# Another timetable for the late key and value groups of a causal attention kernel on eight cores

## The chip, the cores and the metric

The kernel runs as one program on the 8 cores of one Trainium2 chip. Each core has a matrix engine (TensorE, PE in the rows), a vector engine (VectorE, DVE), a scalar engine (ScalarE, ACT), GpSimd (POOL) and a queue engine (SyncE, SP), which run their own instruction streams in order and wait for one another through semaphores. The metric is the device time of the slowest core in microseconds; lower is better. Cores share no data while they run: each has its own 1024 of the 8192 rows of the sequence, spread in pieces of 16 rows so that the causal work is even.

## The reference

One layer of a network on x [8192, 4096], first attention, then a feed-forward part with two of eight experts:

```python
n = layernorm(x)
q = (n @ wq) as 32 heads of 128;  k = n @ wk;  v = n @ wv      # one key and one value head for all
u = softmax(causal(q k^T / sqrt(128)));  x = x + (u v) @ wo
n = layernorm(x)
logits = n @ W_router.T;  w = the two largest of softmax(logits), scaled to sum 1
x = x + n @ W_base.T + b_base + 2 * sum_e w_e (n @ lora_A[e].T) @ lora_B[e].T
```

What matters here is the middle: every core needs keys and values of the whole sequence, normalised, before its scores and weighted sums.

## The kernel before

The work of a core has three stages, one after the other. In the first, its own rows are normalised and transposed and give the queries, while the keys and values of the first 8 of 16 groups of 512 positions are made beside them (the early groups). In the second the attention runs, and the last 8 groups, 8 to 15, are made beside it (the late groups). In the third the output projection and the feed-forward part run as 128 units of 32 matmuls (L603).

The attention is a loop over 1056 batches, and the number of a batch is a **tick**. There are 64 entries e of 16 query rows by 32 heads; entry e has key tiles 0 to e, two to a batch, so entries grow from 1 batch to 32. Each engine runs its own loop over the ticks. TensorE in tick b: `scores(b)` (L518, a matmul of 128x512 for each of two key tiles, and L521 for a mask at an entry's first and last tile), which needs the exponential of b-2 to have left the same double bank `big`; `weighted(b-2)` (L532, two matmuls with the value tiles); the sums of the denominators that are due (L544); and then `late_part(b)`. ScalarE in tick b: one exponential of 128x1024 (L711) into a ring of 8 buffers `uring`, then its `late_part(b)`. VectorE adds the exponentials in groups of three batches (L914, L918, L923) and pairs of groups (L940) for the denominators, inverts them (L949, L951) and normalises the result of an entry (L957, L961). In which tick each of these is due stands in the tables that `sum_ticks` makes; a group of three is added in the tick of its last batch, and so waits for that exponential.

`late_part(tick)` of each engine turns the tick into a group g and an offset o in a window of WINDOW ticks, the first of which begins at tick WINDOW_0, and does what is due at that offset. For one group this is, in order:

- squares (VectorE, L838, eight parts of 128x2048) and column sums of the values and of their squares (TensorE `stat_part`, L366 and L368, a burst of eight matmuls for each part that has 32 columns of weights each);
- the mean (TensorE `mean`, L381; ScalarE copies at L658 and L662), the mean square (L393) and the variance (VectorE L843, L845), and one over the deviation (ScalarE `inverse_std`, L666 and L668);
- 32 key matmuls (L486, one for each chunk of 128 features), VectorE `keys` (L854, L856), 32 value matmuls (L496), VectorE `values` (L865, L869), four transposes (L403) and ScalarE's copy into KV (L672).

All late sums of a group use one bank, `kvb`, so these steps follow one another. The activations come as quarters of a group through a ring of six buffers `xl`, which GpSimd's queue fills (`load_late`, L1110; the weights of keys and values by one transfer of L1142); a quarter's buffer comes free with the value matmuls on it (p_vq).

The order of the work is written out by hand: it is the code order in these loops and the offsets in `late_part`.

## Time and profile before

| | us |
|---|---|
| median of 3 executions | 2897.58 (2894.28 to 2899.46) |
| the profiled execution, slowest core (7): span | 2888.6 |
| what lies around the span, by the median | 9.0 |
| spans of the eight cores | 2876.5 to 2888.6 |
| attention, first exponential to the start of the last, core 7 | 651.9 to 1935.5 |
| TensorE busy | 2735.7 |
| VectorE busy | 1574.5 |
| ScalarE busy | 1447.5 |

The span runs from a core's first to its last instruction; the device time of an execution is longer by what lies around it. All times in rows are counted from the span's start. The busy time of TensorE counts its pipelined matmuls by a modelled end, so that the rate of matmuls is better read from their starts than from their mean length. PEclk is the granted clock of TensorE, 1.00 for the upper of its two levels (2.4 GHz). An exponential starts once a tick, so the time from one start to another over the number of ticks between them is the length of a tick there. With the windows of the kernel before, group g has its squares and column sums in the offsets 1 to 33, its keys in 46 to 69 and its values in 75 to 98 of the 112 ticks from tick 24 + 112(g - 8).

### The profile page before, as it was taken

The numbers are of one execution on the slowest core, as the hardware profiler recorded it, in microseconds if no ns is written. First come the engines' busy times: TensorE is split into PE (matmuls) and PEld (weight loads), VectorE is DVE, ScalarE is ACT, GpSimd is POOL, SyncE is SP. The second block draws the span as 40 slices with busy tenths as digits, with TensorE's granted clock in tenths as the row PEclk, the third lists the DMA queues.
The fourth block names the chain that finished last, engine by engine and source line by source line (L and its number), as shares of the span: only waits on it lengthen the run. The fifth ranks groups of instructions, "written<-read, shape, count | busy, mean of one in ns | idle before, by whom it ended". The sixth has DMA issues, their size and how long they took to land.

```text
span 2888.6 us, 43204 instructions; the slowest of 8 cores (2876.5 to 2888.6 us)
## 1 busy us (share of the span) xinstructions
PE 2735.7 (95%) x13204; PEld 1191.9 (41%) x13204; DVE 1574.5 (55%) x2666; ACT 1447.5 (50%) x1578; POOL 126.4 (4%) x245
## 2 busy tenths in 40 slices
PE   3999999997999999999999999999999998999999
PEld 2444444442333333434343434334444454544444
DVE  6666667747777777676767676761211232312121
ACT  6433334426888888989898989980000032100000
POOL 0000000000000000000000001000010000011000
PEclk8999999999999999999999999999999999999999
DMA  9877666646030302122130103309767769388832
GB/s 268 143 121 126 117 117 117 115 81 117 1 59 1 59 6 54 19 41 37 23 55 5 30 1 54 64 18 187 182 142 161 168 178 223 112 153 178 179 94 71
DMA packets 77037, 280.11 MB, mean 97 GB/s; under 512 B 8720, under 2 KB 9104, under 8 KB 62864
## 3 DMA queue, kind: packets, MB, share of 16 engines
q0 software_dynamic: 33616, 176.24, 35.8%
q1 hardware_dynamic: 38592, 84.33, 9.8%
q10 hardware_dynamic: 4608, 16.78, 2.0%
q8 instruction: 116, 1.90, 0.3%
q14 instruction: 105, 0.86, 0.1%
HBM read 417.89 MB, written 33.55 MB: 156 GB/s over the span
## 4 chain that ended last, share of the span: by engine, by line
PE 70%; ACT 10%; DVE 9%; DMA 6%; issue 5%; DVEq 0%; ACTq 0%; SPq 0%; POOL 0%; POOLq 0%
PE big L603 28%; PE big L438 13%; PE big L518 10%; PE bank L532 8%; ACT uring L711 8%; DMA xres<-xown 2%; DVE tsum L914 2%; DMA qr<-xown 2%; PE big L415 2%; PE bank L417 2%; DVE tsum L918 2%; PE bank L486 2%; PE bank L496 1%; DMA wq<-wqh 1%; PE bank L544 1%
## 5 line engine op out<-in xcount | busy, mean ns | idle before, releaser
L711 ACT ACTIVATE uring<-big,shift 128x1024 bf16<-128x1024 f32 (+1 forms) x1056 | 1113.8, 1100 | 153.4 <-PE big L518 119.9
L518 PE MATMUL big<-qr,KV 128*128 128x512 bf16 x2080 | 632.9, 379 | 36.3 <-ACT uring L711 28.8
L532 PE MATMUL bank<-uring,KV 128*128 128x512 bf16 x2080 | 622.5, 380 | 7.2 <-DVE qr L961 6.6
L603 PE MATMUL big<-xnT,qr 128*128 128x512 bf16 x2816 | 616.6, 379 | 0.9 <-DVE xsum L1065 0.9
L438 PE MATMUL big<-xnT,wq 128*128 128x512 bf16 x2048 | 457.2, 382 | 10.7 <-DVE xnT L808 5.8
L603 PEld LDWEIGHTS big<-xnT,qr 128*128 128x128 bf16 x2816 | 274.6, 98 | 329.1 <-issue 1.6
L1065 DVE TENSOR_TENSOR xsum<-big,xres 128x512 f32<-128x512 f32 x128 | 88.5, 691 | 544.4 <-DMA xres<-xown 206.4
L914 DVE TENSOR_TENSOR tsum<-uring 128x1024 bf16<-128x1024 bf16 x341 | 234.8, 689 | 217.9 <-ACT uring L711 215.2
L518 PEld LDWEIGHTS big<-qr,KV 128*128 128x128 bf16 x2080 | 172.0, 97 | 387.9 <-issue 291.9
L532 PEld LDWEIGHTS bank<-uring,KV 128*128 128x128 bf16 x2080 | 202.1, 97 | 256.9 <-issue 14.6
L438 PEld LDWEIGHTS big<-xnT,wq 128*128 128x128 bf16 x2048 | 200.2, 98 | 252.9 <-issue 21.0
L603 PE MATMUL big<-KV,qr 128*128 128x512 bf16 x1280 | 281.4, 380 | 0.0
L918 DVE TENSOR_TENSOR tsum<-tsum,uring 128x1024 bf16<-128x1024 bf16 x320 | 221.5, 692 | 34.4 <-DVE tsum L914 1.4
L832 DVE TENSOR_TENSOR masks<-masks,kwork 128x512 f32<-128x512 f32 x240 | 166.2, 692 | 114.1 <-ACT kwork L652 114.1
L743 ACT ACTIVATE lnvn<-mvn,epst 128x1 f32<-128x1 f32 x8 | 2.4, 297 | 373.9 <-DVE negmu L1076 373.4
L603 PEld LDWEIGHTS big<-KV,qr 128*128 128x128 bf16 x1280 | 125.2, 98 | 150.4 <-issue 1.1
L923 DVE TENSOR_TENSOR red<-tsum 128x512 bf16<-128x512 bf16 x331 | 140.7, 425 | 34.4
L652 ACT ACTIVATE kwork<-qr 128x512 f32<-128x512 bf16 x128 | 80.6, 630 | 127.6 <-DVE masks L832 92.8
L652 ACT ACTIVATE kwork<-xe 128x512 f32<-128x512 bf16 x128 | 80.7, 631 | 100.6 <-DVE masks L832 100.6
L544 PE MATMUL bank<-red,ones 128*128 128x512 bf16 x204 | 77.5, 380 | 14.4 <-DVE red L940 10.7
L642 ACT CAST qr<-big 128x512 bf16<-128x512 f32 x64 | 37.1, 579 | 106.2 <-PE big L438 106.2
L486 PE MATMUL bank<-xnT 128*128 128x512 bf16 x256 | 86.6, 379 | 1.8 <-DVE kwork L845 1.8
(129 smaller groups left out, 1818.7 us busy)
## 6 DMA issues: line engine op xcount, KB each, us to landing
wq<-wqh POOLq DMA_DIRECT2D x32, 1024.0 KB, 10.8
xnT<-xt POOLq DMA_DIRECT2D x32, 1024.0 KB, 8.8
xnT<-woh POOLq DMA_DIRECT2D x48, 512.0 KB, 22.7
xnT<-wbh POOLq DMA_DIRECT2D x40, 512.0 KB, 25.3
qr<-xown SPq DMA_DIRECT2D x8, 2048.0 KB, 21.4
qr<-xt POOLq DMA_DIRECT2D x16, 1024.0 KB, 9.5
xe<-xt POOLq DMA_DIRECT2D x16, 1024.0 KB, 10.0
xres<-xown SPq DMA_DIRECT2D x64, 256.0 KB, 8.5
```

Source lines behind the costliest of these rows:

```text
L438: ins = t.matmul(qps[hid % 2], wq[ot % 2][:, c * 128:(c + 1) * 128], xnT[:, c * 1024 + hh * 512:c * 1024 + (hh + 1) * 512], start=(c == 0) ...
L486: ins = t.matmul(kvb, wkv_late(c, 0), xl[jq % 6][:, (c % 8) * 512:(c % 8 + 1) * 512], start=(c == 0), stop=(c == NCHUNK - 1))
L518: ins = t.matmul(to, key_tile(j), qr[:, 4096 + e * 512:4096 + (e + 1) * 512], start=True, stop=not masks)
L532: ins = t.matmul(ppv[e % 2], value_tile(j), u_t(b, 1, i), start=(j == 0), stop=(j == e))
L544: t.matmul(den, ones[:], red[last % NRED][:], start=(k == SUMS_BY[e]), stop=(k == SUMS_BY[e + 1] - 1)).then_inc(p_den, 1)
L603: ins = t.matmul(yps[n % NB], raw3[:, tt, c * 128:(c + 1) * 128], ws[s % 3][:, c * 512:(c + 1) * 512], start=(c == 0), stop=(c == 31 and s ...
L652: s.activation(sqf, xe[j % 2][:, r * 512:(r + 1) * 512], AF.Square, bias=0.0, scale=1.0).then_inc(a_sqf, 1)
L711: s.activation(u_t(b, len(tiles)), big[b % 2][:, 0:n], AF.Exp, bias=shift[:], scale=SCALE).then_inc(a_exp, 1)
L832: v.tensor_tensor(kC if last else accs, accs, sqf, OP.add).then_inc(d_as, 1)
L914: v.tensor_tensor(tsum[:], u_t(b0, 2), u_t(b0 + 1, 2), OP.add).then_inc(d_t, 1)
L918: v.tensor_tensor(tsum[:], tsum[:], u_t(b0 + 2, 2), OP.add).then_inc(d_t, 1)
L923: v.tensor_tensor(to[:], x[:, 0:512], x[:, 512:1024], OP.add).then_inc(d_red, 1)
```

## The change

The windows grow from 112 to 117 ticks, and the first begins at tick 12, not 24. The key and value matmuls come one in each tick over 32 ticks (offsets 43 to 74 and 77 to 108), where before 32 of them were spread over 24 ticks, two in every third (offsets 46 to 69 and 75 to 98). The other steps get new offsets, now in tables. VectorE runs its late work of a tick ahead of that tick's inversions and sums, not behind them. The wait of the scores for a late group moves from the first batch of an entry to the batch that reads the group's first tile. GpSimd's queue loads the first two late quarters ahead of the late weights.

```diff
-WINDOW = 112
-WINDOW_0 = 24
+WINDOW = 117
+WINDOW_0 = 12
+SQUARES_AT = {1 + 4 * part: part for part in range(8)}
+STAT_AT = {4 + 4 * part: part for part in range(8)}
+STAT_COPY_AT, MEAN_AT, MEAN_COPY_AT, MEAN_SQUARE_AT, VARIANCE_AT = 33, 35, 36, 38, 40
+KEY_AT = {43 + c: c for c in range(NCHUNK)}
+INVERSE_AT, SCALED_MEAN_AT, KEYS_AT = 44, 47, 75
+VALUE_AT = {77 + c: c for c in range(NCHUNK)}
+VALUES_AT, TRANSPOSES_AT, VALUE_COPY_AT = 109, 112, 113
...
@@ TensorE, late_part @@
-                    if 5 <= o < 37 and (o - 5) % 4 == 0:
-                        part = (o - 5) // 4
+                    if o in STAT_AT:
+                        part = STAT_AT[o]
...
-                    if o == 37:
+                    if o == MEAN_AT:
                         mean(g)
-                    if o == 41:
+                    if o == MEAN_SQUARE_AT:
                         mean_square(g)
-                    for c in range(NCHUNK):
-                        if o != 46 + c * 3 // 4:
-                            continue
+                    if o in KEY_AT:
+                        c = KEY_AT[o]
...
-                    for c in range(NCHUNK):
-                        if o != 75 + c * 3 // 4:
-                            continue
+                    if o in VALUE_AT:
+                        c = VALUE_AT[o]
...
-                    if o == 104:
+                    if o == TRANSPOSES_AT:
                         value_transposes(g)
@@ TensorE, scores @@
-                    if b == FIRST_BATCH[e] and e % 4 == 0:
+                    if e % 4 == 0 and e in tiles:
                         t.wait_ge(d_k, e // 4 + 1)
                         t.wait_ge(a_vt, e // 4 + 1)
@@ ScalarE, late_part @@
-                    if o == 34:
+                    if o == STAT_COPY_AT:
                         copy_stats(g)
-                    if o == 39:
+                    if o == MEAN_COPY_AT:
                         copy_mean(g)
-                    if o == 47:
+                    if o == INVERSE_AT:
                         inverse_std(g)
-                    if o == 106:
+                    if o == VALUE_COPY_AT:
                         copy_values(g)
@@ VectorE, late_part @@
-                    if o == 42:
+                    if o == VARIANCE_AT:
                         variance(g)
-                    if o == 51:
+                    if o == SCALED_MEAN_AT:
                         scaled_mean(g)
-                    if o == 70:
+                    if o == KEYS_AT:
                         keys(g)
-                    if o == 99:
+                    if o == VALUES_AT:
                         values(g)
@@ VectorE, the loop over ticks @@
                 for b in range(INV_TICK[-1][1] + 1):
+                    if b < NBATCH:
+                        late_part(b)
                     while normalised < NENT and INV_TICK[normalised][0] <= b:
...
                     while groups_done < len(GROUPS) and ADD_TICK[groups_done] <= b:
                         add_group(groups_done)
                         groups_done += 1
-                    if b < NBATCH:
-                        late_part(b)
@@ GpSimd @@
                 g.wait_ge(p_q, 64)
+                load_late(0)
+                load_late(1)
                 g.dma_start(xnT[:, 24576:32768], wkvh).then_inc(c_wkvl, 16)
-                for jq in range(4 * (NGROUP - NEARLY)):
+                for jq in range(2, 4 * (NGROUP - NEARLY)):
                     load_late(jq)
```

On TensorE, in the value matmuls of a late group (L496, in the kernel after L506; scores are L518 and L528, weighted sums L532 and L542, the denominators' sums L544 and L554). Before:

```order
L518 MATMUL big<-qr,KV 128x512 x2
L532 MATMUL bank<-uring,KV 128x512 x2
L496 MATMUL bank<-xnT 128x512
L518 MATMUL big<-qr,KV 128x512 x2
L532 MATMUL bank<-uring,KV 128x512 x2
L496 MATMUL bank<-xnT 128x512
L518 MATMUL big<-qr,KV 128x512 x2
L532 MATMUL bank<-uring,KV 128x512 x2
L496 MATMUL bank<-xnT 128x512 x2
```

After:

```order
L528 MATMUL big<-qr,KV 128x512 x2
L542 MATMUL bank<-uring,KV 128x512 x2
L554 MATMUL bank<-red,ones 128x512
L506 MATMUL bank<-xnT 128x512
L528 MATMUL big<-qr,KV 128x512 x2
L542 MATMUL bank<-uring,KV 128x512 x2
L506 MATMUL bank<-xnT 128x512
L528 MATMUL big<-qr,KV 128x512 x2
L542 MATMUL bank<-uring,KV 128x512 x2
L506 MATMUL bank<-xnT 128x512
```

Each tick now holds one value matmul, where every third held two; the keys (L486, after L497) change in the same way.

On VectorE, the last ten steps to the first squares of group 9 (L838, after L848; the other lines of after are those of before plus 10). Before:

```order
L949 STREAM_TRANSPOSE sinv<-bank 128x512
L951 RECIPROCAL inv<-sinv 128x16
L957 STREAM_TRANSPOSE sinv<-inv 128x512
L961 TENSOR_TENSOR qr<-bank,sinv 128x32x16
L914 TENSOR_TENSOR tsum<-uring 128x1024
L918 TENSOR_TENSOR tsum<-tsum,uring 128x1024
L923 TENSOR_TENSOR red<-tsum 128x512
L940 TENSOR_TENSOR red<-red 128x512
L838 TENSOR_TENSOR kwork<-xnT 128x2048
```

After:

```order
L971 TENSOR_TENSOR qr<-bank,sinv 128x32x16
L924 TENSOR_TENSOR tsum<-uring 128x1024
L928 TENSOR_TENSOR tsum<-tsum,uring 128x1024
L933 TENSOR_TENSOR red<-tsum 128x512
L950 TENSOR_TENSOR red<-red 128x512
L924 TENSOR_TENSOR tsum<-uring 128x1024
L928 TENSOR_TENSOR tsum<-tsum,uring 128x1024
L933 TENSOR_TENSOR red<-tsum 128x512
L848 TENSOR_TENSOR kwork<-xnT 128x2048
```

These squares stood behind a normalisation and the sums of the same tick, and stand one group of sums further from a normalisation now.

On VectorE, the keys of group 15 (L854 and L856, after L864 and L866). Before:

```order
L940 TENSOR_TENSOR red<-red 128x512
L914 TENSOR_TENSOR tsum<-uring 128x1024
L918 TENSOR_TENSOR tsum<-tsum,uring 128x1024
L923 TENSOR_TENSOR red<-tsum 128x512
L854 TENSOR_TENSOR kwork<-bank,kwork 128x512
L856 SCALAR_TENSOR_TENSOR KV<-kwork,negS 128x512
```

After:

```order
L959 STREAM_TRANSPOSE sinv<-bank 128x512
L961 RECIPROCAL inv<-sinv 128x16
L967 STREAM_TRANSPOSE sinv<-inv 128x512
L971 TENSOR_TENSOR qr<-bank,sinv 128x32x16
L924 TENSOR_TENSOR tsum<-uring 128x1024
L928 TENSOR_TENSOR tsum<-tsum,uring 128x1024
L933 TENSOR_TENSOR red<-tsum 128x512
L950 TENSOR_TENSOR red<-red 128x512
L864 TENSOR_TENSOR kwork<-bank,kwork 128x512
L866 SCALAR_TENSOR_TENSOR KV<-kwork,negS 128x512
```

A normalisation and a second step of sums stand directly ahead of the keys of this group now.

## Rows read from the trace of the kernel before

**Rows 1.** The page's head: span, busy time and share of each engine.

```profile
span 2888.6 us, 43204 instructions; the slowest of 8 cores (2876.5 to 2888.6 us)
PE 2735.7 (95%) x13204; PEld 1191.9 (41%) x13204; DVE 1574.5 (55%) x2666; ACT 1447.5 (50%) x1578; POOL 126.4 (4%) x245
```

**Rows 2.** Chain that ended last, whole span: shares by engine.

```profile
PE 70%; ACT 10%; DVE 9%; DMA 6%; issue 5%; DVEq 0%; ACTq 0%; SPq 0%; POOL 0%; POOLq 0%
```

**Rows 3.** Instruction groups, 650 to 1936 us: busy us, mean ns | idle before, releasers.

```profile
L711 ACT ACTIVATE uring<-big,shift 128x1024 bf16<-128x1024 f32 x1024 | 1093.4, 1113 | 147.7 <-PE big L518 119.9 <-PE bank L532 9.4 <-PE big L521 9.2
...
L838 DVE TENSOR_TENSOR kwork<-xnT 128x2048 bf16<-128x2048 bf16 x64 | 78.1, 1220 | 2.1 <-DVE red L923 1.0 <-DVE red L910 0.7
...
L854 DVE TENSOR_TENSOR kwork<-bank,kwork 128x512 f32<-128x512 f32 x8 | 5.5, 686 | 0.0
```

**Rows 4.** Stretches of core 7: us, busy (instructions), clock, DMA share, GB/s.

```profile
1793.10:1935.50 142.40, 138.25 (x571) 47.32 (x571) 97.95 (x174) 139.76 (x137) 0.00 (x0) 1.00 0.28 47
...
1345.10:1373.98 28.88, 28.88 (x135) 12.98 (x133) 18.36 (x33) 26.16 (x25) 1.68 (x4) 1.00 0.57 107
...
1316.02:1339.94 23.92, 23.90 (x112) 10.60 (x109) 15.77 (x29) 21.30 (x21) 0.00 (x0) 1.00 0.00 1
```

**Rows 5.** Chain in the value matmuls of group 12, 1340 to 1380 us, by line.

```profile
by line: PE big L518 38.9%; PE bank L532 36.1%; PE bank L496 17.3%; PE bank L544 3.2%; ACT uring L711 2.3%; PE big L521 2.2%; issue 0.6%; ACTq L707 0.0%; ACTq L709 0.0%; ACTq L710 0.0%
```

**Rows 6.** Timeline of TensorE in value matmuls of group 13: start, us, engine, line.

```profile
1492.71 0.59 PE L518 MATMUL big<-qr,KV 128*128 128x512 bf16 x2
1493.14 0.59 PE L532 MATMUL bank<-uring,KV 128*128 128x512 bf16 x2
1493.58 0.38 PE L496 MATMUL bank<-xnT 128*128 128x512 bf16 x1
1493.79 0.59 PE L518 MATMUL big<-qr,KV 128*128 128x512 bf16 x2
...
1497.46 0.59 PE L518 MATMUL big<-qr,KV 128*128 128x512 bf16 x2
```

**Rows 7.** Waits, 650 to 1936 us: us in total, times, longest.

```profile
PE bank L366 <- DVE kwork L838: 23.2, 18, 2.2
...
ACT uring L711 <- DVE red L923: 6.7, 23, 0.6
...
PE bank L486 <- DVE kwork L845: 1.8, 3, 0.7
...
PE bank L403 <- DVE vT L869: 1.1, 1, 1.1
```

**Rows 8.** Timeline of VectorE ahead of a square of group 13.

```profile
1414.85 0.69 DVE L961 TENSOR_TENSOR qr<-bank,sinv 128x512 bf16<-128x512 f32 x1 [0.17 <-DVE sinv L957]
1415.46 0.68 DVE L914 TENSOR_TENSOR tsum<-uring 128x1024 bf16<-128x1024 bf16 x1
...
1417.04 0.42 DVE L923 TENSOR_TENSOR red<-tsum 128x512 bf16<-128x512 bf16 x1
1417.57 0.42 DVE L940 TENSOR_TENSOR red<-red 128x512 bf16<-128x512 bf16 x1
1417.91 1.22 DVE L838 TENSOR_TENSOR kwork<-xnT 128x2048 bf16<-128x2048 bf16 x1
```

**Rows 9.** Timeline of TensorE at the same place.

```profile
1416.83 0.59 PE L532 MATMUL bank<-uring,KV 128*128 128x512 bf16 x2
1419.28 0.38 PE L366 MATMUL bank<-xnT,ones 128*32 128x512 bf16 x1 [1.85 <-DVE kwork L838]
```

**Rows 10.** Stretches of core 7 at ticks 12 to 24 and 24 to 45.

```profile
673.40:693.60 20.20, 15.14 (x55) 5.38 (x53) 14.88 (x29) 12.49 (x13) 0.00 (x0) 0.87 1.02 170
693.60:724.30 30.70, 24.94 (x126) 8.98 (x124) 27.16 (x45) 21.66 (x22) 0.00 (x0) 0.97 0.27 54
```

**Rows 11.** GpSimd's issues at the start of the attention, and landings.

```profile
650.40 0.53 POOL L1142 DMA_DIRECT2D xnT<-wkvh  x1 [29.04 <-PE big L438]
650.92 3.18 POOL L1110 DMA_DIRECT2D xnT<-xt  x6
```

**Rows 12.** DMA issues, 648 to 705 us: size each, median us to landing.

```profile
xnT<-xt POOLq DMA_DIRECT2D x6, 1024.0 KB, 37.2
xnT<-wkvh POOLq DMA_DIRECT2D x1, 2048.0 KB, 16.7
```

More of the change, by code:

```diff
@@ L94, with late_tick @@
 ADD_TICK, DEN_TICK, INV_TICK = sum_ticks()
-WINDOW = 112
-WINDOW_0 = 24
+WINDOW = 117
[7 more added lines that the diff above has]
+VALUES_AT, TRANSPOSES_AT, VALUE_COPY_AT = 109, 112, 113
+def late_tick(tick):
+    return NEARLY + (tick - WINDOW_0) // WINDOW, (tick - WINDOW_0) % WINDOW
 HALVES = [(0, 0), (1, 0), (0, 1), (1, 1)] + [(ot, hh) for ot in range(2, 32) for hh in range(2)]
@@ L463, in late_part @@
                 def late_part(tick):
-                    g, o = NEARLY + (tick - WINDOW_0) // WINDOW, (tick - WINDOW_0) % WINDOW
+                    g, o = late_tick(tick)
                     if not NEARLY <= g < NGROUP:
                         return
-                    if 5 <= o < 37 and (o - 5) % 4 == 0:
-                        part = (o - 5) // 4
+                    if o in STAT_AT:
+                        part = STAT_AT[o]
                         jq = 4 * (g - NEARLY) + part // 2
@@ L714, in late_part @@
                 def late_part(tick):
-                    g, o = NEARLY + (tick - WINDOW_0) // WINDOW, (tick - WINDOW_0) % WINDOW
+                    g, o = late_tick(tick)
                     if not NEARLY <= g < NGROUP:
                         return
-                    if o == 34:
+                    if o == STAT_COPY_AT:
                         copy_stats(g)
-                    if o == 39:
+                    if o == MEAN_COPY_AT:
                         copy_mean(g)
-                    if o == 47:
+                    if o == INVERSE_AT:
                         inverse_std(g)
-                    if o == 106:
+                    if o == VALUE_COPY_AT:
                         copy_values(g)
@@ L966, in late_part @@
                 def late_part(tick):
-                    g, o = NEARLY + (tick - WINDOW_0) // WINDOW, (tick - WINDOW_0) % WINDOW
+                    g, o = late_tick(tick)
                     if not NEARLY <= g < NGROUP:
                         return
-                    if 1 <= o < 33 and (o - 1) % 4 == 0:
-                        part = (o - 1) // 4
+                    if o in SQUARES_AT:
+                        part = SQUARES_AT[o]
                         jq = 4 * (g - NEARLY) + part // 2
```

## The prediction

> **What bounds the kernel now.** I read the page's head and its chain first. TensorE is busy for 95% of the span and holds 70% of the chain that ended last [rows 1, 2], so nearly anything that takes TensorE's time in the attention moves the end one for one; the 128 units behind it are untouched by the change and start when the attention is over. Then I read stretches of the attention, which show two kinds of ticks. Where no late work is due, the last 135 ticks take 142.40 us, 1.055 us a tick, with ScalarE busy for 139.76 of them [rows 4]: there the exponentials set the pace. In the 24 ticks of the value matmuls of group 12 a tick takes 28.88 / 24 = 1.203 us, TensorE is busy in all of it, and ScalarE only in 26.16 us; 20 key ticks take 23.92 us, 1.196 each [rows 4]. The chain through the value ticks is TensorE's throughout [rows 5]. So key and value ticks are bound by TensorE, plain ticks by ScalarE. Last I read the waits: in the attention TensorE stands 23.2 us, in 18 pieces, for VectorE's squares ahead of the column sums, and very little for the other late steps of VectorE [rows 7].
>
> **Part one, the spread of the key and value matmuls.** First the price of a matmul. From 1492.71 to 1497.46 us TensorE starts 22 matmuls of 512 columns without a break [rows 6], 0.216 us each; the 379 ns that groups show are overlapped. The 28.88 us of the value run are then 28.88 / 0.216 = 133.7 matmuls; 32 are values, the other 101.7 are 4.24 a tick (four for scores and weighted sums, the rest masks and denominators). With one chunk a tick there are 5.24, or 1.132 us, still above the 1.055 of a plain tick. So each of the 64 new ticks costs 1.132: 72.4 us a group. Before, 48 ticks at 1.203 and the 16 plain ticks now used up cost 57.7 + 16.9 = 74.6 us. The gain is 2.2 us a group and 17.3 us over eight. No work is removed: 16 more ticks a group lend their TensorE slack (1.055 less 4.24 x 0.216 = 0.916, so 0.14 us a tick, 16 x 0.14 = 2.2). Bounds: nothing, if a tick with one chunk took 1.165 for some friction between the two engines; and at most 64 x (1.132 - 1.055) = 4.9 us a group more, if they fell to a plain tick's time. I take 17.3, because before there is no friction visible at a higher load.
>
> TensorE's rate decides this term: starts 0.216 us apart [rows 6]. The Trainium skill (TensorE: Matmul & The Clock Gate, section Back-to-back issue gap) says that a real stream of weight loads and matmuls sustains about 131 ns a matmul at 512 columns; by that the value ticks would need 5.57 x 0.131 = 0.73 us of TensorE, ScalarE would bind them anyway and this part would be worth nothing. The trace does not agree, it has 0.216.
>
> **Part two, VectorE's late work in front.** It reads as a promise of earlier squares, but the front of tick b+1 comes right behind the sums of tick b, so it is the old place with the label moved by one. The squares keep the offsets 1, 5, ... and so move one tick earlier, and their column sums move from 5, 9, ... to 4, 8, ...: between the two lie as many sums and exponentials as before. What changes is which ticks they meet. The long waits have one cause: a normalisation and a group's sums in the tick ahead of the squares. There the normalisation starts at 1414.85, the sums at 1415.46, the squares at 1417.91 and end at 1419.13, while TensorE had its last matmul in hand at 1416.83 and gets on at 1419.28, 1.85 us late [rows 8, 9]. By the tick tables (sum_ticks against the windows), 9 of the 64 squares sat so before: 9 x 1.85 = 16.7 of the 23.2 us; the other nine waits are 6.5 us, 0.73 each, and sit behind three-batch sums with a pair sum. In the new windows 5 squares sit behind a normalisation and sums in one tick, one of them without the pair sum (0.53 us less, L923 to L940 in [rows 8]): 8.7 us. Three more follow a pair sum, two a normalisation three ticks back, and I add two for the short entries at the start: 7 x 0.73 = 5.1. Thirteen follow sums without the pair sum, 0.53 us earlier, and should just pass. Sum 13.8, gain 23.2 - 13.8 = 9.4 us. TensorE has more than its share in this stage too, so a wait counts in full. Bounds: 0 (as many waits elsewhere) and 14 us.
>
> **Part three, the tighter steps.** Ahead of the values TensorE waits for the first step of `keys`. Before, five ticks lay between (70 and 75) and no wait shows. Now it is the front of 75, that is the end of 74, against 77: three. TensorE comes there two ticks, 2.1 us, after the exponential of 74 has ended. VectorE, if sums fall in 74, is ready 0.05 + 1.92 + 0.69 + 0.15 = 2.8 us after it (sums without the pair sum 2.45 - 0.53, the step itself, and the hand-over of 0.15 us [rows 3, 8, 9]): a wait of 0.7, with the pair sum 1.2. Behind a normalisation it is the 1.85 above, less 0.53 for a shorter step (0.69 for 1.22, rows 3), plus a tick less of cover: 2.4. By the tables, groups 8 and 15 meet a normalisation, 10 and 12 plain sums, 11 a pair sum, 9, 13 and 14 none: 4.8 + 1.4 + 1.2 = 7.4 us lost. The transposes lose a tick of cover too, but no late `values` meets a normalisation any more: the 1.1 us of before [rows 7] goes, 0.9 net. The wait ahead of the keys stays (1.8 us [rows 7]). The mean and its copies move closer, each still behind the exponential that covers it; ScalarE's 1.3 us for the deviation stay among key ticks. I take 0 for these. Part three: +6.5 us, bounds 0 and +12.
>
> **Part four, the earlier start.** In ticks 12 to 24 VectorE is busy 14.88 of 20.20 us and in 24 to 45, with five squares, 27.16 of 30.70 [rows 10]: with entries this short the inversions and normalisations set the pace. Three squares more now fall in the region, 3 x 1.22 = 3.7 us [rows 3], and three bursts of column sums less in the ticks behind, some 0.4 us each beyond what is hidden: +2.5 us, bounds 0 and +6. The loads: six quarters and the weights are issued from 650.40, the weights land after 16.7 us and a quarter about every 6.5 behind them, the median quarter after 37.2 [rows 11, 12]. Two quarters ahead of the weights are there by some 667; the first is needed at about 673, the weights not before tick 55. So the new order hides them. The moved wait in `scores` is needed: copies of group 15 end in tick 944, behind 930, where the entry begins, and before 960, where it is now asked for. It costs nothing in either place.
>
> **The sum.** -17.3 - 9.4 + 6.5 + 2.5 = -17.7 us on a span of 2888.6, so 2870.9; with the 9.0 us that lie between this span and the median of the runs, 2897.58, it gives 2880 us.
>
> **The rivals.** (a) Friction: a tick with one chunk takes 1.165, since TensorE and ScalarE now run within 0.08 us of each other and each jitter costs both. Part one is nil: 2897. Against it: with 0.15 us between them TensorE was busy in all of the stretch [rows 4]. (b) The rule of 131 ns, as worked out above, also leaves part one out and the time at 2897; as a mechanism here, ScalarE would bind key ticks, against its 26.16 us of 28.88. (c) The waits for squares stay at 23 us, as the new alignments only move them: 2889. (d) Slower: VectorE's late steps now hold up sums, and through the ring of 8 buffers the exponentials. Their place is the 64 squares of 1.22 us; the price, if half of them pushed an exponential by their length, 39 us: 2880 + 39 = 2919. It decides from the point where VectorE lags so far that ScalarE waits for `red`; today that is 6.7 us in 23 times [rows 7], and the place of the work among the sums hardly changes.
>
> **How the numbers follow.** My forecast case, 2868 to 2890, has 0.78; (a) 0.07, (b) 0.02, (c) 0.08, (d) 0.05. The low end comes from part one with ticks somewhat below 1.132 and part three at nothing, the high end of the range, 2893, takes in (c) and part three at 12. About 0.2%, 5.8 us, is what a measurement can tell from no change, so faster means under 2891.8: the forecast case and most of (c), 0.85. Within 0.2%: (a), (b) and the rest of (c), less a little, 0.09. Slower, (d) and the worst of (a): 0.06.
>
> **What would show it.** In the profile of the changed kernel: value stretches with TensorE busy throughout and 1.13 us a tick (right), or ScalarE-bound or broken by idle time (a). Waits of L379 for VectorE's squares near 14 us, not 23. A new wait of the first value matmul (L506) for the first step of `keys`, about 7 us in five pieces. Ticks 12 to 45 longer by 2 to 3 us. GpSimd's loads never waited for by VectorE. The prediction is wrong if ticks with one chunk cost over 1.16 us, or if exponentials wait for `red` for more than some 15 us.

## The result and the profile after

Five executions of the changed kernel have a median of 2884.0 us, against 2897.58 before. The ratio of the times is 0.9956, with a 95% interval of 0.994 to 0.9971, so the change makes the kernel 0.44% faster, 13.6 us by the medians; 2880 was forecast, 17.7 us less than before. Ratios here and below leave out executions in which one half of the chip ran at a lower clock, and for e4, whose profiled execution was one of these, lengths and waits are those of the other half, cores 4 to 7.

The page of the kernel after, its head and the chain of work that ended last:

```profile
span 2881.2 us, 43204 instructions; the slowest of 8 cores (2863.5 to 2881.2 us)
...
PE 2727.9 (95%) x13204; PEld 1198.4 (42%) x13204; DVE 1572.8 (55%) x2666; ACT 1448.5 (50%) x1578; POOL 126.5 (4%) x245
...
PE 65%; ACT 10%; DVE 10%; DMA 9%; issue 5%; DVEq 1%; ACTq 0%; SPq 0%; POOL 0%; POOLq 0%
```

The instructions are as many as before and TensorE's share is the same 95% [rows 1, 2]. So the page as a whole tells nothing of the change; it has to be read by stretches. A better measure than the span, which is that of another core each time (7 before, 5 after), is the length of the attention: from the first to the last start of an exponential, averaged over the eight cores. It was 1284.9 us (1283.5 to 1287.2 over the cores) and is 1272.5 (1270.7 to 1274.3), 12.4 us less. The stage behind it takes about as long as before (949.1 against 947.7 us on average). This length is used for every kernel below, and it is steadier than the time: its spread over the cores is at most 5.1 us, and 6.6 in e4.

Stretches of core 5 after the change: start and end, us, busy time (instructions) of PE, PEld, DVE, ACT and POOL, granted clock, DMA share, GB/s. The first is the 107 ticks behind the last late group, the second the 32 value ticks of group 13, the third ticks 12 to 24 and the fourth ticks 24 to 45:

```profile
1810.90:1923.60 112.70, 109.31 (x453) 37.42 (x452) 77.15 (x137) 110.65 (x108) 0.00 (x0) 1.00 0.41 67
1486.29:1522.63 36.34, 36.34 (x169) 16.21 (x168) 23.62 (x43) 34.25 (x34) 1.68 (x4) 1.00 0.47 88
674.20:694.70 20.50, 15.39 (x70) 5.31 (x68) 17.35 (x31) 12.36 (x12) 0.00 (x0) 0.92 0.99 164
694.70:730.00 35.30, 28.12 (x140) 9.33 (x140) 29.72 (x49) 21.74 (x22) 0.00 (x0) 0.91 0.23 48
```

A plain tick takes 112.70 / 107 = 1.053 us, as before (1.055, [rows 4]). A tick with one value matmul takes 36.34 / 32 = 1.136 us where 1.132 was forecast, with TensorE busy in all of it and ScalarE in 34.25 us; before, the packed ticks took 1.203 [rows 4]. The two early stretches, 20.20 and 30.70 us at a granted clock of 0.87 and 0.97 before [rows 10], take 20.50 and 35.30 at 0.92 and 0.91 on this core.

Waits of TensorE after, 650 to 1925 us, with total, times and longest:

```profile
PE big L528 <- ACT uring L721: 26.8, 88, 1.1
PE bank L554 <- DVE red L950: 14.2, 13, 2.2
PE bank L379 <- DVE kwork L848: 13.5, 14, 1.9
PE bank L506 <- DVE kwork L864: 7.4, 5, 2.7
PE bank L542 <- DVE qr L971: 6.6, 5, 2.4
...
PE bank L497 <- DVE kwork L855: 2.2, 4, 1.1
...
PE bank L416 <- DVE vT L879: 0.3, 1, 0.3
```

The waits for squares (L379) fell from 23.2 us [rows 7] to 13.5, where 13.8 was forecast; averaged over the cores they fell from 23.3 to 14.2. The first value matmul (L506) waits for `keys` 7.4 us in five pieces, the forecast figure. The second line is the one that the prediction had no term for. Before, the same wait, for the denominators' sums, was

```profile
PE bank L544 <- DVE red L940: 10.7, 11, 2.1
```

in the whole attention. Most of that lies in the short entries at the start. From 860 us on, where the late groups 9 to 15 are, before had

```profile
PE bank L366 <- DVE kwork L838: 19.2, 15, 2.0
PE bank L544 <- DVE red L940: 1.6, 3, 1.1
```

and after has

```profile
PE bank L379 <- DVE kwork L848: 11.3, 12, 1.9
PE bank L554 <- DVE red L950: 5.4, 8, 1.4
PE bank L506 <- DVE kwork L864: 5.1, 4, 2.7
```

Squares 7.9 us less, denominators 3.8 more, and the new wait for `keys` 5.1 (its fifth piece is ahead of 860). These are one core before against another after. Averaged over the eight cores, from tick 141 to the last, which is nearly all of groups 9 to 15, the three are 8.5 less, 3.8 more and 5.2.

### The profile page after: what moved, and what is told of

Same layout as the page of the kernel before. It is cut to its first block, busy times and chain, and to the rows that moved or that the text cites. A ratio compares the mean times of both kernels' runs of the same rounds, so it can differ in the third digit from the quotient of the medians.

```text
span 2881.2 us, 43204 instructions; the slowest of 8 cores (2863.5 to 2881.2 us)
## 1 busy us (share of the span) xinstructions
PE 2727.9 (95%) x13204; PEld 1198.4 (42%) x13204; DVE 1572.8 (55%) x2666; ACT 1448.5 (50%) x1578; POOL 126.5 (4%) x245
## 4 chain that ended last, share of the span: by engine, by line
PE 65%; ACT 10%; DVE 10%; DMA 9%; issue 5%; DVEq 1%; ACTq 0%; SPq 0%; POOL 0%; POOLq 0%
PE big L613 25%; PE big L451 13%; PE big L528 9%; ACT uring L721 9%; PE bank L542 8%; DMA xres<-xown 5%; DVE tsum L924 2%; DMA qr<-xown 2%; DVE tsum L928 2%; PE big L428 2%; PE bank L430 2%; PE bank L506 1%; DMA wq<-wqh 1%; PE bank L497 1%; DVE kwork L848 1%
## 5 line engine op out<-in xcount | busy, mean ns | idle before, releaser
L528 PE MATMUL big<-qr,KV 128*128 128x512 bf16 x2080 | 633.6, 380 | 32.2 <-ACT uring L721 26.8
L542 PE MATMUL bank<-uring,KV 128*128 128x512 bf16 x2080 | 623.1, 380 | 7.2 <-DVE qr L971 6.6
L528 PEld LDWEIGHTS big<-qr,KV 128*128 128x128 bf16 x2080 | 176.9, 97 | 364.9 <-issue 282.1
L542 PEld LDWEIGHTS bank<-uring,KV 128*128 128x128 bf16 x2080 | 202.5, 98 | 256.9 <-issue 15.0
L506 PE MATMUL bank<-xnT 128*128 128x512 bf16 x256 | 97.5, 381 | 7.4 <-DVE kwork L864 7.4
L497 PE MATMUL bank<-xnT 128*128 128x512 bf16 x256 | 97.0, 379 | 2.2 <-DVE kwork L855 2.2
L554 PE MATMUL bank<-red,ones 128*128 128x512 bf16 x204 | 77.4, 380 | 18.1 <-DVE red L950 14.2
```

Of the source, the lines that this page charges most:

```text
L497: ins = t.matmul(kvb, wkv_late(c, 0), xl[jq % 6][:, (c % 8) * 512:(c % 8 + 1) * 512], start=(c == 0), stop=(c == NCHUNK - 1))
L506: ins = t.matmul(kvb, wkv_late(c, 1), xl[jq % 6][:, (c % 8) * 512:(c % 8 + 1) * 512], start=(c == 0), stop=(c == NCHUNK - 1))
L528: ins = t.matmul(to, key_tile(j), qr[:, 4096 + e * 512:4096 + (e + 1) * 512], start=True, stop=not masks)
L542: ins = t.matmul(ppv[e % 2], value_tile(j), u_t(b, 1, i), start=(j == 0), stop=(j == e))
```

## Experiments

All are edits of the changed kernel, timed in turn with the kernel before on the same chip. "Ratio" is to the kernel before; attention lengths are the mean of the eight cores, to be set against 1272.5 after and 1284.9 before. Waits are those of one core, the slowest, where nothing else is said. e1 to e4, e5 to e8 and e9 with e10 ran on three different chips; nothing here tests what that alone does to a length, but for e7, which differs from after by 0.2 us.

**The matmuls packed again (e1).** All else stays as changed.

```diff
-                    if o in KEY_AT:
-                        c = KEY_AT[o]
+                    for c in range(NCHUNK):
+                        if o != 43 + c * 3 // 4:
+                            continue
...
-                    if o in VALUE_AT:
-                        c = VALUE_AT[o]
+                    for c in range(NCHUNK):
+                        if o != 77 + c * 3 // 4:
+                            continue
```

> The changed kernel with one thing undone: the 32 key and 32 value matmuls of a late group come over 24 ticks again, two in every third, from the same first tick (offsets 43 and 77); all other steps stay where they are. Theory (the spread lends TensorE's slack of 16 more ticks a group, 0.14 us each): key and value ticks take 1.20 us again, with 16 plain ticks of 1.05 behind them, so the attention gets longer by 8 x 2.2 = 17 us by the prediction's sum, 8 x 1.2 = 10 us by what the two profiles show; value ticks that are empty before VectorE's step give 0 otherwise. The waits of the first value matmul for the keys' first step stay at 7 us or shrink by some, since the keys end 8 ticks earlier but VectorE's step keeps its tick. Rival (TensorE's matmuls do not bound these ticks, or friction eats it all): within 3 us of the changed kernel.

Measured: ratio 1.0021 (1.001 to 1.0032), attention 1290.6 us, 18.1 more than after. Stretches of core 3 in group 13, first the 24 packed value ticks, then the eight plain ticks that they leave free:

```profile
1493.01:1521.46 28.45, 28.45 (x133) 12.90 (x132) 18.60 (x34) 25.81 (x25) 1.68 (x4) 1.00 0.61 111
1521.46:1530.05 8.59, 8.48 (x38) 3.15 (x36) 5.00 (x9) 8.44 (x10) 0.44 (x1) 1.00 0.70 125
```

28.45 + 8.59 = 37.04 us for the 32 ticks that take 36.34 when spread, so packing costs 0.70 us here, where the prediction had 1.1 for each of the two runs of a group. Over all eight groups, averaged over the cores, it costs 6.0 us in the key ticks, 10.1 in the value ticks and 2.0 elsewhere, together 18.1. That sum holds 1.2 us of longer waits for VectorE and some 0.8 from TensorE's clock (worked out in the next section), so the packing itself costs some 16 us, 2.0 a group. Part one is the whole gain: without it the changed kernel is slower than before by 5.7 us of attention. That second number matters as much as the first, since it is what all other parts do together, and the prediction had -9.4 + 6.5 + 2.5 = -0.4 for them.

**The values two ticks later (e2).** This gives `keys` its five ticks of cover back.

```diff
-VALUE_AT = {77 + c: c for c in range(NCHUNK)}
-VALUES_AT, TRANSPOSES_AT, VALUE_COPY_AT = 109, 112, 113
+VALUE_AT = {79 + c: c for c in range(NCHUNK)}
+VALUES_AT, TRANSPOSES_AT, VALUE_COPY_AT = 111, 114, 115
```

> The changed kernel with the value matmuls, VectorE's values, the transposes and the copy two ticks later (79 to 110, 111, 114, 115). Theory: the first value matmul then has five ticks, not three, behind VectorE's first step of the keys, as in the kernel before, and its waits of 7.4 us in five pieces (groups 8, 10, 11, 12, 15) go to under 1 us; the attention is shorter by 6 to 7 us. Rival (those waits are covered elsewhere, ScalarE being behind anyway): no change, within 2 us.

Measured: ratio 0.9949 (0.9933 to 0.9965), attention 1270.4 us, only 2.1 less than after. The wait for `keys` is gone from the waits of this kernel, and another one that was 0.3 us has grown:

```profile
PE bank L416 <- DVE vT L879: 6.7, 6, 2.1
```

The transposes wait for `values`. By the tick tables this step now comes directly behind the sums of three batches in six groups (9 to 13 and 15), once with a normalisation ahead of them, where in after it did so in none; the waits are six. The expectation missed because it named the wait that goes and did not look at what the other moved steps meet. It is the same kind of error as the one in the prediction. The repair is e6.

**The late groups from tick 24 again (e3).** With windows of 117 ticks there is room for both starts.

```diff
-WINDOW_0 = 12
+WINDOW_0 = 24
```

> The changed kernel with the first window at tick 24, as before the change, and not 12; windows of 117 ticks. Theory: ticks 12 to 45 lose the 4.5 us that the early start cost there (VectorE's three more squares among short entries), of which the same late work in later ticks gives back some 2; the squares meet a normalisation in 5 ticks as at 12 and wait some 14 us, the keys of one group and not two end behind a normalisation: 2 us less. Together 3 to 5 us faster than the changed kernel. Rival: the start does not matter, or the later start runs into the scores' wait at tick 960 (copies of group 15 end in tick 956): same or slower.

Measured: ratio 0.9972 (0.9959 to 0.9986), attention 1276.6 us, 4.1 more than after. The expectation that the early start costs its full 3 to 5 us fell. The time from the first exponential to tick 141, behind the windows of the first late group in both kernels, is 192.0 us before, 195.1 after and 192.1 here, so the early start does cost some 3 us there. A part of them is TensorE's clock: up to tick 141 it is at the lower level for 14.9 us in after and for 9.0 here. But twelve ticks' shift changes what every later step meets. The windows of groups 9 to 15 take 984.3 us here against 978.9 after, 5.4 more, and the waits show where:

```profile
PE bank L506 <- DVE kwork L864: 8.1, 6, 2.6
PE bank L497 <- DVE kwork L855: 4.5, 6, 1.0
```

With the squares' 14.2 and the transposes' 2.4 these are above the 7.4, 2.2, 13.5 and 0.3 of after. The denominators' waits are fewer, though: from tick 141 on 2.3 us against 5.5, averaged over the cores. A start cannot be priced apart from the alignment that it brings.

**VectorE's late work behind the sums (e4).** The order of before, with the offsets of the change.

```diff
-                    if b < NBATCH:
-                        late_part(b)
                     while normalised < NENT and INV_TICK[normalised][0] <= b:
...
                         groups_done += 1
+                    if b < NBATCH:
+                        late_part(b)
```

> The changed kernel with VectorE's late work of a tick behind that tick's inversions and sums again, all offsets as changed. Theory (the front of a tick is the old place behind the sums of the tick before, and counts as one tick of distance): every late step of VectorE is one tick closer to the TensorE step that waits for it. Waits of the column sums for the squares rise from 13.5 to about 30 us, those of the first value matmul for the keys from 7.4 to about 15, those of the first key matmul for the variance from 2.2 to about 7, the transposes get 2 more: 25 to 35 us slower than the changed kernel. Rival (being in front of the sums has a worth or a price of its own, by holding up sums and through the ring of eight buffers the exponentials): another number, and a change in the waits of exponentials for the sums.

Measured: ratio 1.0096 (1.008 to 1.0112). On cores 4 to 7 the attention takes 1313.2 us, 41.2 more than after on the same cores (1272.0), where 25 to 35 were expected. Waits of TensorE on core 5, 650 to 1970 us:

```profile
PE bank L379 <- DVE kwork L848: 36.5, 28, 2.6
PE bank L506 <- DVE kwork L864: 12.7, 7, 3.5
PE bank L554 <- DVE red L950: 10.4, 11, 1.9
PE bank L497 <- DVE kwork L855: 4.8, 6, 1.5
PE bank L416 <- DVE vT L879: 2.9, 3, 2.3
```

The late work one tick later behind the same offsets lets squares wait 23.0 us more, `keys` 5.3, the variance 2.6, the transposes 2.6, while the denominators wait 3.8 less. So the place on VectorE and the offset are one decision: the move to the front is what makes the tighter offsets bearable, and the denominators pay a part of it. These five lines differ from those of after by 23.0 + 5.3 + 2.6 + 2.6 - 3.8 = 29.7 us, while the attention grew by 41.2. Most of the other 11 us can be put down to TensorE's clock. From tick 141 on core 5 is at a granted clock of 0.50 for 27.3 us, in pieces behind its long waits, and in after for none. Two of these stretches, of which the first comes behind the longest wait for squares and the second behind the longest for `keys`:

```profile
1287.40:1290.80 3.40, 3.40 (x10) 1.20 (x10) 2.20 (x3) 1.65 (x2) 0.00 (x0) 0.50 0.00 0
1659.40:1666.20 6.80, 5.89 (x14) 2.17 (x15) 3.32 (x6) 2.23 (x2) 0.00 (x0) 0.50 0.00 0
```

What that costs is worked out in the next section.

**Seven of the 64 squares ahead of sums (e5).** Squares that would be placed in the tick behind a normalisation with sums, or behind sums with a pair sum, move one offset earlier and so ahead of them.

```diff
+def squares_due(g, o):
+    for part in range(8):
+        t = WINDOW_0 + WINDOW * (g - NEARLY) + 4 * part
+        sums = [i for i, a in enumerate(ADD_TICK) if a == t and GROUPS[i][2] - GROUPS[i][1] == 3]
+        clash = sums and (any(i in SUM_ENDING for i in sums) or any(n == t for _, n in INV_TICK))
+        if o == 4 * part + (0 if clash and g > NEARLY else 1):
+            return part
+    return None
...
-                    if o in SQUARES_AT:
-                        part = SQUARES_AT[o]
+                    part = squares_due(g, o)
+                    if part is not None:
```

> The changed kernel with 7 of its 64 squares on VectorE moved ahead of the normalisation and sums that stood directly before them: those of groups 9 to 15 that follow, in the same tick, three-batch sums with a pair sum or a normalisation. TensorE's steps keep their offsets. Theory (a wait of TensorE for the squares comes from what stands before them in that tick and counts in full): the waits for squares fall from 13.5 us to about 4, the attention gets 8 to 10 us shorter, less some 1 to 3 us where the sums, now 1.2 us later, make TensorE's denominators wait. Rival (the waits only uncover another bound, ScalarE's pace or the denominators): waits fall, but the attention is shorter by under 3 us.

Measured: ratio 0.9942 (0.9922 to 0.9963), attention 1265.7 us, 6.8 less than after. Its waits (every line number is 12 higher than in after):

```profile
PE bank L566 <- DVE red L962: 15.4, 16, 2.2
PE bank L518 <- DVE kwork L876: 7.4, 5, 2.7
PE bank L391 <- DVE kwork L860: 4.2, 7, 0.9
```

The squares' waits fall from 13.5 to 4.2 us, the denominators' rise from 14.2 to 15.4, `keys` stays. On these cores 9.3 us of waits for squares gone bring 6.8 us; with the 1.2 that came in it is 6.8 of 8.1, 0.84. Averaged over the eight cores, all waits of TensorE for VectorE fall by 7.6 us, so it is 6.8 of 7.6, 0.9. The prediction counted a wait for squares in full.

**The values' steps given room (e6).** As e2, with the transposes a further tick back.

```diff
-VALUE_AT = {77 + c: c for c in range(NCHUNK)}
-VALUES_AT, TRANSPOSES_AT, VALUE_COPY_AT = 109, 112, 113
+VALUE_AT = {79 + c: c for c in range(NCHUNK)}
+VALUES_AT, TRANSPOSES_AT, VALUE_COPY_AT = 111, 115, 116
```

> The changed kernel with the value matmuls and VectorE's values two ticks later (79 to 110, 111), as in the run with them alone, but the transposes at 115 and the copy at 116, one tick further off. There the waits of the value matmuls for the keys (7.4 us) had gone and six waits of the transposes for VectorE's values, 6.7 us, had come, with the attention 2.1 us shorter. Theory (both kinds of waits count in full, five ticks between a VectorE step and its reader cover all but a normalisation): both kinds together under 2 us, attention 7 to 9 us shorter than the changed kernel's. Rival (the small effect of that run was not due to the transposes): again about 2 us.

Measured: ratio 0.9934 (0.9914 to 0.9953), attention 1265.5 us, 7.0 less than after. The wait of L506 is gone, and of the transposes there stands

```profile
PE bank L416 <- DVE vT L879: 0.9, 1, 0.9
```

So part three's 7.4 us was real, and its end is worth 7.0, though not all by the waits themselves: TensorE is also at the lower clock for 12.4 us of the attention and not 17.1. And e2's failure was the transposes': one tick more of cover turns 6.7 us of them into 0.9.

**The late weights loaded first again (e7).**

```diff
                 g.wait_ge(p_q, 64)
-                load_late(0)
-                load_late(1)
                 g.dma_start(xnT[:, 24576:32768], wkvh).then_inc(c_wkvl, 16)
-                for jq in range(2, 4 * (NGROUP - NEARLY)):
+                for jq in range(0, 4 * (NGROUP - NEARLY)):
                     load_late(jq)
```

> The changed kernel with the late weights loaded ahead of all late quarters again. Theory (loads have room either way or nearly): the first quarter lands near 673.5 us and the first squares are due near 674; no change in time, at most 1 us longer in the first 24 ticks. Rival (the order of the loads is what keeps the early start cheap): VectorE stands for the first quarters and the first 45 ticks get 3 us or more longer.

Measured: ratio 0.9958 (0.9945 to 0.9972), attention 1272.3 us, 0.2 less than after. The order of the loads is worth nothing, as the prediction had it.

**Both repairs (e8).** The edits of e5 and e6 together.

> The changed kernel with both edits, the seven squares ahead and the value steps at 79 to 110, 111, 115 and 116. Theory: the two gains add, the attention is 14 to 18 us shorter than the changed kernel's 1272.5 us. Rival (removing one kind of wait uncovers the other, or denominators): less than the larger of the two gains plus 3 us.

Measured: ratio 0.9901 (0.9881 to 0.9921), attention 1256.9 us, 15.6 less than after, a little more than 6.8 + 7.0 = 13.8. Its waits are those of e5 (15.4 us for the denominators, 4.1 for the squares), without the one for `keys`; the transposes' is 0.9 us as in e6.

**The denominators' sums a tick later (e9).** This is on the changed kernel alone, without the repairs, and tests the missed term.

```diff
-        slack = 5 if e >= 12 else 3
+        slack = 6 if e >= 12 else 3
```

> The changed kernel with TensorE's sums of the denominators of entries from 12 on due six and not five ticks behind the addition (slack = 6), which also puts inversion and normalisation a tick later. Theory (the denominators' waits for VectorE's pair sums, which rose in groups 9 to 15 from 3.8 to 7.7 us with the change and which the prediction had at nothing, count in full): these waits go, some 6 us; by the tables no normalisation then shares a tick with three-batch sums ahead of squares or keys, so the waits for squares lose some 4 x 1.2 and those for the keys 2 x 1.2 us. Attention 8 to 13 us shorter than 1272.5. Rival (the denominators' waits stand beside other waits and cost nothing): at most the 7 us of squares and keys, times the 0.7 that moving squares gave per us of wait, so 5 us.

Measured: ratio 0.9897 (0.9863 to 0.9932), attention 1261.3 us, 11.2 less than after.

```profile
PE bank L379 <- DVE kwork L848: 13.5, 17, 1.5
PE bank L554 <- DVE red L950: 8.9, 5, 2.8
PE bank L506 <- DVE kwork L864: 5.1, 6, 1.6
```

Past 860 us no wait of L554 for the pair sum is left; the 8.9 are all in the short entries at the start, whose slack stays 3. 5.4 us of denominators' waits went, and 2.3 of the wait for `keys`, since the normalisations, planned behind the denominators, move by a tick too. That is 7.7 us of waits for 11.2 us of attention, so more went than these lines hold. A part is the clock: from tick 141 on none of the eight cores is at the lower level, where after has 2.1 us of it on average. Exponentials wait less for `red` too, 4.6 us in place of 13.6. It is an improvement in its own right, but a mixed witness for the size of the missed term: that the waits of L554 were there, and cost time, it shows; how much of the 11.2 is theirs alone it does not.

**All three (e10).** e8 with the slack of e9.

> The kernel with both edits (seven squares ahead, value steps at 79 to 110, 111, 115 and 116; attention 1256.9 us) and the slack of six ticks for the denominators. Theory: the waits for squares and keys are gone there already, so what is left is the denominators' part: waits of 7 to 8 us in groups 9 to 15 go, attention 4 to 8 us shorter, near 1251. Rival: within 2 us of 1256.9, since the end of a TensorE wait for a denominator is made up in the next ticks.

Measured: ratio 0.9877 (0.9842 to 0.9912), attention 1255.3 us, 1.6 less than e8. The expected 4 to 8 did not come; the rival had the number, within 2 us, but not the reason that it gave.

```profile
PE bank L391 <- DVE kwork L860: 12.7, 14, 1.5
PE bank L566 <- DVE red L962: 9.0, 5, 2.8
```

The denominators' waits fell by 6.4 us and the squares' rose by 8.6, and those of the weighted sums for a normalisation rose by 2.9 (5.4 to 8.3, averaged over the cores, all ahead of tick 141). So what was removed in one place came back in others. The rule of e5 looks for a normalisation in the same tick as the group's sums ahead of a square. By the tick tables, four squares (two in group 10, one each in groups 11 and 15) stood two ticks behind a normalisation in e8 and stand one behind it now, without such sums in that tick, so the rule does not see them. Three of the four longest waits (1.3 to 1.5 us) are in these groups, the fourth is in group 8, and the waits grew in the others too, which this does not explain. Still e10 is the fastest kernel run, with 2862.5 us by the median (e8 2869.2), 1.2% below before; its interval and e8's overlap.

## Why the prediction came out as it did

The time was right to 4 us, inside the range and faster as forecast. The attention is 12.4 us shorter where 17.7 was forecast, so 5.3 us of gain are missing, and terms that were left out are among the reasons. The terms one by one:

- **Part one, the spread: right.** 17.3 us forecast from starts 0.216 us apart [rows 6], 18.1 by e1 and some 16 without what else changed there. Value ticks without a break take 1.136 us against 1.132. Key ticks, those at offsets 45 to 75 in groups 9 to 15, take 1.115 to 1.143 on core 5. The rival of friction (1.165) is out. The rule of 131 ns a matmul in the Trainium skill (TensorE: Matmul & The Clock Gate, section Back-to-back issue gap), by which this term would have been nothing, does not agree with these runs either.
- **Part two, the squares: right, also in what such a wait is worth.** 23.2 to 13.5 us, forecast 13.8, so rival (c) is out. In e5, from tick 141 on and averaged over the cores, the squares' waits fall by 9.2 us, the denominators' rise by 1.1 and the stretch is 7.0 us shorter, although TensorE is at the lower clock for 1.3 us more. "A wait counts in full" is thus near the truth.
- **Part three, the tighter steps: right.** 7.4 us for the first value matmul in five pieces, 7.0 by e6. The pieces are 2.2, 0.7, 1.0, 0.7 and 2.7 us where 2.4, 0.7, 1.2, 0.7 and 2.4 were forecast; that the sum agrees to the digit is luck. The transposes' 1.1 us fell to 0.3. The longest piece, in group 15, is a normalisation and a pair sum ahead of `keys`. VectorE after, at that place:

```profile
1761.90 0.69 DVE L971 TENSOR_TENSOR qr<-bank,sinv 128x512 bf16<-128x512 f32 x1 [0.17 <-DVE sinv L967]
...
1764.97 0.42 DVE L950 TENSOR_TENSOR red<-red 128x512 bf16<-128x512 bf16 x1
1765.31 0.68 DVE L864 TENSOR_TENSOR kwork<-bank,kwork 128x512 f32<-128x512 f32 x1
```

and TensorE, which had its matmuls in hand at 1762.82 and gets on 0.15 us behind the end of L864:

```profile
1762.82 0.59 PE L542 MATMUL bank<-uring,KV 128*128 128x512 bf16 x2
1766.14 0.38 PE L506 MATMUL bank<-xnT 128*128 128x512 bf16 x1 [2.73 <-DVE kwork L864]
```

- **The missed term, priced at nothing.** Of VectorE's late work in front of the sums the prediction asked only who waits for the late work, and rival (d) only whether exponentials would. Nobody asked who waits for the sums. It is TensorE, at the denominators (L554). In group 14 it reads so on VectorE:

```profile
1623.01 0.69 DVE L864 TENSOR_TENSOR kwork<-bank,kwork 128x512 f32<-128x512 f32 x1
1623.81 0.75 DVE L866 SCALAR_TENSOR_TENSOR KV<-kwork,negS 128x512 bf16<-128x512 f32 x1
1624.48 0.70 DVE L967 STREAM_TRANSPOSE sinv<-inv 128x512 f32<-128x512 f32 x1
...
1628.07 0.42 DVE L950 TENSOR_TENSOR red<-red 128x512 bf16<-128x512 bf16 x1
```

and on TensorE:

```profile
1628.75 0.38 PE L554 MATMUL bank<-red,ones 128*128 128x512 bf16 x1 [0.99 <-DVE red L950]
```

The keys' two steps, 1.47 us with what lies between them, stand ahead of the normalisation, behind which the sums and the pair sum wait. Without them the pair sum would have ended before TensorE asked for it. Averaged over the cores, such waits grew from tick 141 on from 1.7 to 5.5 us, and in ticks 12 to 45 from 7.3 to 9.3; in between they fell, so that 2.9 us is left over the whole attention. In e4, with the late work behind the sums, they are 7.1 us in ticks 12 to 45, as before, and 3.4 from tick 141 on, halfway. In e3, with the late work in front but twelve ticks later, they are 2.3 from tick 141 on. So in the late groups the place on VectorE makes a part of them and the alignment of the offsets another, and no run here has the one without the other.

- **Part four, the earlier start: priced at about half of what it costs.** +2.5 us forecast for ticks 12 to 45, bounds 0 and 6. Averaged over the cores, ticks 12 to 24 take 0.7 us more, 24 to 45 3.8 and 45 to 60 0.4: 4.5 us against the term's 2.5, and 4.9 in all. The squares' own time was in the term, the denominators' waits in the same ticks (2.0 us more) were not; its step "three squares more" was priced by VectorE's busy time alone.
- **The loads: right** (e7, 0.2 us).
- **Rival (d)** did not come. Exponentials wait for `red` 13.7 us in place of 6.7 [rows 7], below the 15 named:

```profile
ACT uring L721 <- DVE red L933: 13.7, 52, 1.9
```

Their number rose too, from 23 to 52. Most are 0.18 us long, and three in four stand in key and value ticks, where TensorE binds; what the others cost was not tested.

- **A second missed term: the clock behind long waits.** In the traces of all kernels here (of e4 on cores 4 to 7), whenever TensorE's granted clock falls to 0.50, the lower of its two levels (1.2 GHz), between tick 141 and the last, it does so at one of the engine's long waits for VectorE, which are 1.83 to 3.46 us. The same wait often has a fall on some cores and none on others. On core 5 the wait of 2.73 us shown above has none. On core 3 after the same wait of the same kernel it reads

```profile
1767.40:1774.20 6.80, 5.88 (x14) 2.12 (x15) 3.25 (x6) 2.23 (x2) 0.00 (x0) 0.50 0.00 0
```

and the matmuls start 0.43 us apart:

```profile
1768.32 0.59 PE L506 MATMUL bank<-xnT 128*128 128x512 bf16 x1 [2.73 <-DVE kwork L864]
1768.71 1.06 PE L528 MATMUL big<-qr,KV 128*128 128x512 bf16 x2
1769.56 1.06 PE L542 MATMUL bank<-uring,KV 128*128 128x512 bf16 x2
```

What it costs can be read from the cores of one kernel, whose waits are nearly the same. From tick 141 to the last start, after takes 1076.5 us on cores 2, 5 and 6, which have no such stretch, and 1079.4 on core 3, which has 6.8 us of them. e4 takes 1113.0 us on core 4 with 13.7 us at the lower clock, and 1118.9 to 1119.1 on cores 5 to 7 with 27.3. Both give some 0.44 us lost for each us at 0.50. That closes e4: from tick 141 on it takes 40.6 us more than after on the same cores and has 23.0 us more at the lower clock, worth 10.1; the other 30.5 stand against 29.1 us of waits for VectorE. So there a wait costs its own length, and the long ones cost what the clock takes on top.

Put together, averaged over the cores: the parts other than one were to come to -0.4 us and come to +5.7 (e1 against before), 3.9 of them ahead of tick 141. Between before and after, the first 141 ticks take 3.1 us more and the rest takes 15.5 less. In the rest the spread is worth 14.7 (17.3 us of e1 there, less 0.9 of waits and 1.7 of clock), the clock 1.5, since after has 2.1 us at 0.50 there and before 5.5, and the waits for VectorE come to +0.4: squares -8.5, `keys` +5.2, denominators +3.8, the others -0.1. That is 15.8 for the 15.5 measured. What the forecast lacked is then the denominators' 3.8 us, 2.0 in part four, 1.3 in part one, and 0.7 of clock, as it gives 1.5 from tick 141 on but takes some 2.2 in ticks 45 to 141, where after has 4.9 us at 0.50 and before none. These come to 7.8 us for the 5.3 that are missing; the difference is not settled.

Left open is why the worth of a wait still differs between the edits once the clock is taken out. For each us of waits for VectorE that went, from tick 141 on, the gain is 0.6 us in e6, 0.8 in e8, 0.9 in e5, 1.1 in e10 and 1.2 in e9. The two highest are the kernels in which exponentials wait least for `red` there (1.6 and 3.8 us against 12.2 after); that this is the reason was not tested.

## What to carry to other kernels

When late work is moved ahead of other work on an engine, list both sides: who waits for what is moved, and who waits for what it is moved past. Here the first was priced to a few tenths of a us and the second not at all, and that was the largest thing missed (3.8 us of waits in groups 9 to 15). A long wait can cost more than its length, since the matrix engine's clock may fall behind it (10 us of the 41 in e4), so the longest waits are the first to remove. Steps with fixed offsets against a periodic schedule need each step's neighbours read from the tick tables for every group, as for `keys`, where this gave each wait to within 0.4 us; shifting all by twelve ticks (e3) or two steps by two (e2) moves a wait as readily as it removes one. And where one engine binds some ticks and another the rest, spreading the first engine's work into the other ticks is a gain that can be computed: the crowded ticks get shorter by what leaves them, and a tick that takes some in gets longer only by what exceeds the pace of the engine that bound it.

## What the runs showed of the hardware

TensorE takes matmuls of 512 columns at 0.216 us from start to start and keeps to it through whole stretches in which scores, weighted sums and value matmuls alternate, at a granted clock of 1.00: the 32 value ticks of group 13 take 36.3 us on each of the eight cores. After the change, on core 5 in group 15, right behind the start at 1766.14 that was shown above:

```profile
1766.36 0.59 PE L528 MATMUL big<-qr,KV 128*128 128x512 bf16 x2
1766.79 0.59 PE L542 MATMUL bank<-uring,KV 128*128 128x512 bf16 x2
1767.22 0.38 PE L506 MATMUL bank<-xnT 128*128 128x512 bf16 x1
```

From 1766.14 to 1767.22 are five matmuls, 0.216 each: on this core the rate is full from the first one on after a wait of 2.73 us. It need not be: behind the same wait core 3 runs at 0.43 us a matmul and a granted clock of 0.50 until 1774.20, and cores 0, 1 and 4 have shorter stretches of it there. Friction between TensorE and ScalarE, which run within 7% of each other in these ticks (1.132 against 1.055 us a tick), is 0.004 us a tick in the value stretch above.
